# Two graph layers in one block: barriers between the stages removed, gathers and scatter-adds re-paced, last layer's second product streamed

### What does this kernel compute?

```python
# part 1, two rounds, then a residual layer norm
for l in range(2):
    agg = segment_sum(x[src], dst)
    x = tanh((x + agg) @ W1[l] + b1[l]) @ W2[l] + b2[l]
x = layernorm(x_in + x)
# part 2, then a residual layer norm
m   = relu(relu(concat(h[src], h[dst]) @ eW1 + eb1) @ eW2 + eb2)   # per edge
m_i = segment_sum(m, src)
out = layernorm(h + h + relu(concat(h, m_i) @ nW1 + nb1) @ nW2 + nb2)
```

### What does the change do?

All four stages stand in one block; each engine passes from stage to stage by itself, and semaphores guard the places where one stage reads what another wrote. The tiles of all stages lie in one arena, stage over stage. The gathers of a stage are spread over its windows so that they end one window (stage 1) or three windows (stages 2 and 3) before the adds do; the rings of gathered rows have ten slots instead of eight. Stage 3 sums and adds by windows of four tiles instead of two, and POOL alternates half of a window's gathers, two adds, the other half, two adds. In stage 4 the tables of h are fetched ahead of the end of the adds, and the second product keeps `nw2` as weights and streams the hidden values, 512 columns twice, into the two halves of the partitions; its result is copied by VectorE and transposed back by TensorE. Shortened diff:

```diff
+def due(total, first, after):
+    span = WINS - 1 - after
+    return [min(total, first - (first - total) * u // span) for u in range(WINS)]
 # stage 1, POOL
-                        first_gathers = 12
-                        for u in range(-first_gathers, WINS):
+            to_gather, done = due(TILES, 56, 1), 0
+            for u in range(WINS):
+                for k in range(done, to_gather[u]):
...
+                    gather(x, gat["s"], k, xs_all[:, k, :], g_in[b % TEN])
...
+                scatter_add(agg0, scat["d"], u, added0)
 # stage 2, POOL
-                        for u in range(-GATHER_LEAD, WINS + ADD_LAG):
+            pool.wait_ge(added0, 16 * TILES)
+            to_gather, done = due(TILES, 18, 3), 0
 # stage 3, POOL
-                    for t in range(-GATHER_LEAD, STEPS + ADD_LAG):
-                        a = t + GATHER_LEAD
...
-                            scatter_add(msum, scat["s"], a * G, G, a % FOUR, addedm)
+            to_gather, done = due(2 * TILES, 38, 3), 0
+            for u in range(WINS):
+                middle = (done + to_gather[u]) // 2 if u else to_gather[u]
+                for upto, some in ((middle, (0, 1)), (to_gather[u], (2, 3))):
+                    for k in range(done, upto):
...
+                        gather(rec, gat["sd"[q % 2]], a * G + q // 2, rg[:, a % TEN, q, :], g_in[a % TEN])
+                    done = upto
+                    if some[0] == 0:
...
+                        pool.wait_ge(v3, u + 1)
+                    for j in some:
+                        scatter_one(msum, scat["s"], u, j, addedm)
 # stage 4, SyncE: h and hT ahead, msum behind the last add
+                if t == -1:
+                    sp.wait_ge(addedm, 16 * TILES)
+                    for a in range(LEAD5):
+                        sp.dma_start(ain5[:, a % SIX, :], chunk_of(msum, a)).then_inc(m_in[a % SIX], 16)
 # stage 4, TensorE
-                            for r in range(ROWS):
-                                place = (1 - r % 2) * 512 + r // 2 * P
-                                last = nc.tensor.matmul(bank[4 + a % 2][:, r * D:(r + 1) * D],
-                                                        hidN[:, a % 2, place:place + P], nw2[:, :],
-                                                        start=True, stop=True)
-                            last.then_inc(on_ps, 1)
+                    for q in range(4):
+                        last = nc.tensor.transpose(bank[6 + a % 2][:, q * P:(q + 1) * P],
+                                                   onT[:, a % 2, q * P:(q + 1) * P], ident[:, :])
+                    last.then_inc(on_ps, 1)
...
+                    for s in range(2):
+                        last = nc.tensor.matmul(bank[4 + a % 2][(1 - s) * D:(2 - s) * D, :], nw2[:, :],
+                                                hidN[:, a % 2, s * 512:(s + 1) * 512], start=True, stop=True)
+                    last.then_inc(onT_ps, 1)
 # stage 4, VectorE
+                    nc.vector.tensor_copy(onT[:, o % 2, :], bank[4 + o % 2][:, :]).then_inc(onT5, 1)
 # one block for all
+        with nc.Block() as block:
+            @block.gpsimd
+            def _(pool):
+                gpsimd_first(pool)
+                gpsimd_second(pool)
+                gpsimd_third(pool)
+                gpsimd_fourth(pool)
```

More of the change, by code:

```diff
@@ L1 @@
+import math
 import concourse.bass as bass
@@ L27 @@
 MAGIC = 1597463007.0
-assert TILES % WIN == 0 and TABLE >= N + G * P and TABLE + SPARE >= PAD_ROW + P and LAST_PARTS * ROWS == N - (STEPS - 1) * CHUNK
+W_DMAS = 25
+NEWTON = 11
+assert TILES % WIN == 0 and TABLE + SPARE >= PAD_ROW + P and LAST_PARTS * ROWS == N - (STEPS - 1) * CHUNK
 assert ZDMAS * P * ZCOLS == TABLE * D
-DEEP = 8
 FOUR = 4
+SIX = 6
+TEN = 10
+ARENA = 37888
+ES = 2 * G
+EW = ES * D
+SS = ROWS + ES
 def here(t):
@@ L81, in chunk_of, with window_rows @@
             return table[t * CHUNK:t * CHUNK + n * ROWS, :].rearrange("(p r) d -> p (r d)", p=n)
-        def window_rows(rows, first, count):
-            return rows[first:first + count, :].rearrange("t e -> (t e)").partition_broadcast(P)
+        def window_rows(n, u):
+            return lists[n][1][u * WIN:(u + 1) * WIN, :].rearrange("t e -> (t e)").partition_broadcast(P)
         def by_row(a):
@@ new lines, in gnn_kernel @@
+        first = Area(0)
+        xs_all = first.tile(TILES, D)
+        zeros = first.tile(ZCOLS)
+        idx_rows = {n: first.tile(2, P).bitcast(i32) for n in "sd"}
+        idx_rowf = {n: first.tile(2, P) for n in "sd"}
+        away = {n: first.tile(TILES) for n in "sd"}
+        diff = first.tile(P).bitcast(i32)
+        sparei = first.tile(WIN).bitcast(i32)
+        spare = first.tile(WIN)
+        seen = first.tile(WIN, WIN * P)
+        cnt = {n: first.tile(WIN) for n in "sd"}
+        move = {n: first.tile(WIN) for n in "sd"}
@@ new lines, in gnn_kernel @@
+        second = first
+        as_ring = second.tile(TEN, G, D)
+        ye = second.tile(2, G * D)
+        yeT = second.tile(2, P)
+        hidE = second.tile(2, P)
+        x1e = second.tile(2, WIN, D)
+        xin = second.tile(FOUR, 512)
+        ain = second.tile(FOUR, 512)
+        yd = second.tile(2, 512)
+        ydT = second.tile(2, 512)
+        hd = second.tile(2, 512)
+        xcen = second.tile(512)
+        xsum = second.tile(ROWS)
+        xmean = second.tile(ROWS)
+        recs = second.tile(FOUR, ROWS, 2 * D)
@@ new lines, in gnn_kernel @@
+        third = Area(0)
+        rch = third.tile(FOUR, ROWS, WIDE)
+        rg = third.tile(TEN, ES, WIDE)
+        third_rest = Area(third.at)
+        ze = third_rest.tile(2, EW)
+        zd = third_rest.tile(2, 512)
+        zeT = third_rest.tile(2, EW)
+        zdT = third_rest.tile(2, 512)
+        the = third_rest.tile(2, EW)
+        thd = third_rest.tile(2, 512)
+        rese = third_rest.tile(2, EW)
+        resd = third_rest.tile(2, 512)
+        sqe = third_rest.tile(2, EW)
+        sqd = third_rest.tile(2, 512)
@@ new lines, in gnn_kernel @@
+        xin5 = third_rest.tile(SIX, 512)
+        fourth = Area(0)
+        ain5 = fourth.tile(SIX, 512)
+        hidN = fourth.tile(2, 1024)
+        base = fourth.tile(FOUR, 512)
+        res = fourth.tile(FOUR, 512)
+        sq = fourth.tile(2, 512)
+        fin = fourth.tile(2, 512)
+        onT = fourth.tile(2, 512)
+        ssum = fourth.tile(2, ROWS)
+        vep = fourth.tile(FOUR, ROWS)
+        std, rt, sqr, fac, rstd = (fourth.tile(2, ROWS) for _ in range(5))
+        assert fourth.at <= third.at
@@ L124, in gnn_kernel @@
         turns = sem("turns")
-        g_in = ring("g_in", DEEP)
+        g_in = ring("g_in", TEN)
         def gathered(stage, t):
[L128 to L131, removed]
+            each = (G, G, ES)
+            return 16 * (sum(each[:stage]) * uses(t % TEN, TEN) + each[stage] * turn(t, TEN))
@@ L138, in pair, with equal_pairs @@
             return eq[:, slot, at:at + P]
-        def equal_pairs(n, slot, rows, first, count, eq_ready):
-            for i in range(count):
+        def equal_pairs(n, u, some):
+            for i in some:
                 at = i * (i + 1) // 2 * P
-                last = nc.vector.tensor_scalar(eq[:, slot, at:at + (i + 1) * P], rows[:, 0:(i + 1) * P],
-                                               col[n][:, first + i:first + i + 1], None, ALU.is_equal)
-            last.then_inc(eq_ready, 1)
@@ L147, in window_sums @@
[L147 to L151, removed]
-            return last
[L154 to L158, removed]
@@ new lines, in equal_pairs, with window_sums @@
+                last = nc.vector.tensor_scalar(eq[:, u % 2, at:at + (i + 1) * P], rowbc[n][:, u % 2, 0:(i + 1) * P],
+                                               col[n][:, u * WIN + i:u * WIN + i + 1], None, ALU.is_equal)
+            return last
+        def window_sums(u, psum, values):
+            for j in range(WIN):
+                for i in range(j, WIN):
+                    last = nc.tensor.matmul(psum[:, j * D:(j + 1) * D], pair(u % 2, i, j), values(i),
+                                            start=(i == j), stop=(i == WIN - 1))
+            return last
@@ new lines, in scatter_one, with scatter_add, gather @@
+        def scatter_one(table, index, u, j, added):
+            k = u * WIN + j
+            nc.gpsimd.indirect_dma_start(
+                table, bass.IndirectOffsetOnAxis(ap=index[:, k:k + 1], axis=0),
+                vout[:, u % FOUR, j, :], None, compute_op=ALU.add).then_inc(added, 16)
+        def scatter_add(table, index, u, added):
+            for j in range(WIN):
+                scatter_one(table, index, u, j, added)
+        def gather(table, index, k, to, landed):
+            nc.gpsimd.indirect_dma_start(
+                to, None, table, bass.IndirectOffsetOnAxis(ap=index[:, k:k + 1], axis=0)).then_inc(landed, 16)
@@ new lines, in scatter_rows @@
+        def scatter_rows(dve, u, n, count, done):
+            for k in range(WIN):
+                last = nc.vector.scalar_tensor_tensor(
```

(270 more changed lines are left out.)

1451 lines of the change are left out of this document (570 added, 881 removed).

### Where does the old version spend its time?

One profiled execution on the slowest core, in us unless ns is written; L12 is line 12 of the kernel. 1 busy time (PEld: TensorE's weight loads), 2 busy tenths in 40 slices (PEclk: granted clock), 3 DMA queues, 4 the chain that ended last, 5 costly groups with the idle time before them and its releaser, 6 DMA issues. The chain is left out here.

```text
span 2677.7 us, 37655 instructions
## 1 busy us (share of the span) xinstructions
PE 1777.5 (66%) x10294; PEld 1388.7 (52%) x10294; DVE 1574.2 (59%) x5225; ACT 943.3 (35%) x2060; POOL 1859.0 (69%) x1479
## 2 busy tenths in 40 slices
PE   0533333342477777777747777778777774899998
PEld 0533333331366555665635555555555553677776
DVE  1743334341476767676647777766766673455555
ACT  0000000000122222222235555554545442677776
POOL 6688888876688888888767788777877785122222
PEclk9999999999988888878879999998999997999999
DMA  9966666663577777777767777777777783988986
GB/s 381 301 152 146 141 151 138 138 158 45 142 210 201 205 200 203 199 197 197 173 189 219 220 216 221 214 207 202 213 206 208 206 213 64 270 271 267 276 268 190
DMA packets 503681, 537.04 MB, mean 201 GB/s; under 512 B 224254, under 2 KB 344844, under 8 KB 501684
## 3 DMA queue, kind: packets, MB, share of 16 engines
q1 hardware_dynamic: 382864, 437.57, 52.5%
q0 software_dynamic: 116032, 70.74, 18.9%
q10 hardware_dynamic: 4580, 26.32, 2.5%
HBM read 308.89 MB, written 225.55 MB: 200 GB/s over the span
## 5 line engine op out<-in xcount | busy, mean ns | idle before, releaser
L150 PE MATMUL bank<-xs_all,eq 128*128 128x64 f32 x980 | 220.1, 422 | 400.6 <-ACT vout L296 342.8
L150 PEld LDWEIGHTS bank<-xs_all,eq 128*128 128x128 f32 x980 | 212.5, 331 | 408.3 <-issue 349.6
L156 POOL DMA_INDIRECT agg<-vout,scat_d x196 | 321.0, 1638 | 98.9 <-issue 58.2
L156 POOL DMA_INDIRECT rec<-vout,scat_sum x196 | 322.1, 1643 | 75.2 <-issue 58.2
L156 POOL DMA_INDIRECT msum<-vout,scat_s x196 | 316.6, 1616 | 77.6 <-issue 73.7
L143 DVE TENSOR_SCALAR eq<-rowbc_d,col_d 128x128 f32<-128x128 int32 (+3 forms) x392 | 128.8, 402 | 342.0 <-PE bank L150 279.4
L1095 POOL TENSOR_TENSOR fin<-res,rstd 128x512 f32<-128x512 f32 x98 | 102.1, 1042 | 305.1 <-DVE rstd L968 288.0
L161 POOL DMA_INDIRECT as_ring<-agg,gat_s x196 | 202.2, 1032 | 67.8 <-issue 56.4
L161 POOL DMA_INDIRECT rg<-rec,gat_s x196 | 201.7, 1029 | 66.0 <-issue 58.8
L161 POOL DMA_INDIRECT rg<-rec,gat_d x196 | 198.7, 1014 | 59.7 <-issue 59.4
L161 POOL DMA_INDIRECT xs_all<-in_x_dram,gat_s x196 | 190.7, 973 | 65.2 <-issue 49.0
(11 more groups left out here) (138 smaller groups left out, 4652.4 us busy)
## 6 DMA issues: line engine op xcount, KB each, us to landing
rch<-rec SPq DMA_DIRECT2D x98, 768.0 KB, 5.2
rec<-recs SPq DMA_DIRECT2D x98, 512.0 KB, 5.3
agg<-zeros ACTq DMA_DIRECT2D x14, 1792.0 KB, 31.7
rowbc_d<-rows_dst SPq DMA_DIRECT2D x98, 256.0 KB, 3.7
rec<-zeros SPq DMA_DIRECT2D x98, 256.0 KB
msum<-zeros SPq DMA_DIRECT2D x98, 256.0 KB, 5.0
ain<-agg SPq DMA_DIRECT2D x98, 256.0 KB, 5.0
h<-hrow SPq DMA_DIRECT2D x98, 256.0 KB, 2.3
```

Of the source, the lines that this page charges most:

```text
L150: last = nc.tensor.matmul(psum[:, j * D:(j + 1) * D], pair(slot, i, j), values(i), start=(i == j), stop=(i == count - 1))
L156: nc.gpsimd.indirect_dma_start(table, bass.IndirectOffsetOnAxis(ap=index[:, first + j:first + j + 1], axis=0), vout[:, slot, j, :], None, ...
```

### How long did it take before?

| what | value |
|---|---|
| time, median of 3 runs | 2678.8 us (2676.32 to 2683.07) |
| profiled execution, time / span | 2679.85 / 2677.7 us |
| busy in the span | PE 1777.5, DVE 1574.2, ACT 943.3, POOL 1859.0 us |
| stages by their POOL work, about | 1: to 682 us; 2: 689 to 1352; 3: 1355 to 2268; 4: 2280 to the end |
| PE, DVE, ACT, POOL busy in 1800 to 2210 us (stage 3) | 320.55, 288.16, 206.85, 328.32 of 410 us |
| the same in 2290 to 2677 us (stage 4) | 377.97, 227.89, 291.61, 102.13 of 387 us, DMA share 0.84 |
| steps of stage 4 in 2300 to 2600 us | 77, so 3.90 us each |
| POOL's idle time before an add of stage 1 that waits for the sums | 36.0 us in 11 waits, the longest 12.8 us |

### What was expected?

Stages 1 to 3 were taken as bound by GpSimd's issue, stage 4 by TensorE. 2210 us to the adds' end, 358 or 425 for stage 4 and 25 of start and end give 2593 or 2660; named 2615, range 2575 to 2670 us.

### Did it help?

New time over old: 1.0065, so slower.

The changed kernel takes 2703.34 us (median of 26 runs) against 2678.99 us before, 0.9% more; over the fast runs, those within 1.5% of the fastest of their kernel, the ratio is 1.0065, with a 95% interval of 1.0046 to 1.0083. Its runs also spread: 2672.8 us at a mean granted TensorE clock of 0.931 (a share of 2.4 GHz; the lower level, 1.2 GHz, is 0.50), 2746.36 us at 0.898, where the runs of before lie within 10.2 us. The execution that was profiled (2678.12 us, span 2676.2 us, mean clock 0.927) is one of the quicker ones and takes no longer than before. So it shows where gains and losses lie, but the 24 us that the median lost are not in its trace.

What follows compares the result with a forecast made beforehand.

Steps and rivals of the forecast that it cites:

- bound by GpSimd's issue: Stages 1 to 3: issue of indirect DMAs sets a floor of 627, 627 and 888 us, 2142 us together.
- the gaps: Start, lone adds ending stage 1, meetings of all engines, empty stretch of at least 10 us before stage 4; some 55 us saved.
- 888 us of issue: Stage 3: 98 steps of 9.06 us, each four gathers and two adds issued back to back by GpSimd.
- the adds end at about 2210 us: End of stage 3: 2142 us of issue, about 15 us of start, 50 us of filling and draining; some 55 us earlier.
- the forecast's two sums: Whole kernel: 2593 us if stage 4's two streams overlap, 2660 us if they run one after the other.
- the one with overlapping streams: Whole kernel at 2593 us, with stage 4 at 358 us; overlap was given 0.55.
- ends slower, at about 2730 us: Whole kernel: stage 3 bound by compute, 72 us more, and stage 4's streams not overlapping; slower was given 0.08.
- bound by its compute at 9.8 us a step: Stage 3: windows of four add products and comparisons to TensorE and VectorE, costing 72 us more.
- a step of stage 4 takes 3.65 us: Stage 4: 3.48 us on TensorE with overlapping streams, about 3.65 with coupling to ScalarE and DMAs, down from 3.90; 358 us.

### Why was the prediction wrong?

The main cause of the outcome: in the third stage the sums of equal edges were gathered into windows of four tiles, so ten products stand in every second step, and TensorE idles some 1.8 us in the other. The granted clock fell after many of those waits (47 of 164 slices of 5 us below full clock, against 6). Two steps, which take 17.5 us at full clock, then took 18.9 to 23.1 us, where GpSimd's issue takes 18.12 us, and the stage took 957.5 us instead of 912.2 us. That took back nearly all of the 47 us gained elsewhere in the profiled execution. With six unread products put into the idle stretch the stage took 911.5 us and the kernel 2636.18 us, 1.6% less than before the change, where the change alone took 0.65% more. Two steps at full clock took 17.5 us there as well, and 19 slices were below full clock, so the fill acted through the clock and not through the pace.

1. That stages 1 to 3 are bound by GpSimd's issue and that the change, which keeps every gather and add, can only take the gaps: right for stages 1 and 2, which are 25 and 5 us shorter, and the failing step for stage 3. With 888 us of issue the stage was to become shorter than the 912.2 us of before, and took 957.5 us. The issue took 9.06 us a step, but the loop of VectorE, TensorE and ScalarE was close under it: before the change the waits of TensorE for VectorE ended 8.64 us apart in one step, after it 8.75 us on average in two steps at full clock. So little slack doesn't carry frequent losses of clock. A single one it did carry: before the change GpSimd issued 26 indirect DMAs in 40 us at a mean clock of 0.83, as many as in some stretches at 1.00. That TensorE and VectorE were busy 0.7 to 0.8 of the time told nothing of that: the loop is a chain.

2. That the adds end at about 2210 us, some 55 us earlier: the last add starts at 2282.08 us, 16 us later than before. Of the forecast's two sums the one with overlapping streams, 2593 us, is the one that applies (item 4); the profiled execution's 2676 us lie 83 us above it, 72 of them in this term and 11 behind it. With the idle stretch filled the last add starts at 2230.70 us, 36 us earlier than before. So even then the term is some 20 us short: stages 1 and 2 gave 26 and 9 us, and stage 3 as a whole took as long as before (911.5 and 912.2 us), with a wait of 11.36 us for the last sums.

3. That it ends slower, at about 2730 us, if stage 3 becomes bound by its compute at 9.8 us a step while the two streams of stage 4 don't overlap: the first half is what happened, at an average of 820 us / (516 / 6) = 9.53 us a step in the profiled execution, and it needed no second half. The mechanism named was the added work; the runs refute that. With the same ten products spread over two steps the kernel took 2660.74 us, and with six more products in every second step, in the idle stretch, 2636.18 us. The chance of 0.08 given to slower was too low for a loop that stood so near its limit.

4. That the two streams into separate halves of the partitions overlap, in 0.86 us, and a step of stage 4 takes 3.65 us: right in kind. Both take 1.01 us, where two in turn would take 1.72, and a step takes 3.75 us instead of 3.90. The stretch behind the last add is 17 us shorter (394.1 instead of 411.3 us), the earlier fetch included. The Trainium skill, "TensorEngine Tiling (Array Packing)", section "Key Properties", says that different tiles of the array work independently and can multiply in parallel; the trace agrees, with 1.01 us for two streams. The same section says that a change of tiling drains the engine; the four transposes ahead of the streams take 0.53 us, and those behind them 0.49, instead of 0.45, which fits, but no run here isolates it.

5. That GpSimd's new order of gathers and adds costs nothing, as only their number was counted: not borne out as a whole. With the third stage's windows put back to two tiles and that order kept the kernel took 2640.75 us, and the filled kernel, with the order kept too, took as long in the stage as before the change; so the order alone isn't the cause. But the time was lost on GpSimd mainly in waits for earlier adds to land, 30.8 us in 1380 to 2200 us, against 5.0 us for the sums; with the idle stretch filled 5.5 us were left. With the ten products spread over two steps such waits came to 31.2 us, the first of 3.73 us in a stretch at full clock. Why the adds land late stays open, and whether another order or lead of the gathers would avoid it wasn't tried. With windows of two tiles, too, the stage took 928.8 us where before it took 912.2, and VectorE waited 36.6 us for gathers, against 3.9 us before.

6. The profiled execution, 2678.12 us, shows the gains eaten up and not the median's loss. Its clock is 0.927; the median run is 25 us longer, and the longest, 2746.36 us, has 0.898. That this too is the third stage wasn't traced, but with the idle stretch filled four runs lie within 13.5 us, at clocks of 0.940 to 0.951.

The Trainium skill, "TensorE: Matmul & The Clock Gate", section "HAM oscillation — how this bites in real kernels", describes a kernel whose short bursts of products alternate with waits, so that the clock falls again and again and each burst starts at half of it. The trace agrees in kind: 21 groups of slices below full clock, some at 0.50, all through the stage, and products of 4.50 us that take 2.42 at full clock. But here not every one of the 43 waits was followed by a fall, and at 1.76 to 2.03 us they are shorter than the 3 to 5 us that the page gives for its kernel.

### What carries over to other kernels?

Where one engine's issue binds a loop, look at how far under it the chain of the other engines runs, step by step, and not at their busy shares; a margin of a few per cent is soon spent by losses of clock. Work gathered into every second step also gathers TensorE's idle time there: spread it, or put the work where the engine waits. When runs of one kernel scatter, set them against the mean granted clock before looking for a cause elsewhere.

### What did the runs show of the hardware that was not expected?

TensorE fell to its lower level (0.50 of 2.4 GHz, 1.2 GHz) behind idle stretches of 1.8 to 2.0 us in a loop where it was busy for 0.8 of the time, and 294 products that nobody reads, 1.45 us in each such stretch, made the kernel 67 us faster than it was without them. With the stretch filled the clock still fell, in 11 groups of slices instead of 21.
